# One product and one transpose for k, and another order of SyncE's turn, in a diagonal state-space kernel

## The chip, the cores and the metric

The kernel runs on one core of a Trainium2 chip. The metric is the device time of one execution in microseconds. The core has five engines with queues of their own: PE (TensorE), DVE (VectorE), ACT (ScalarE), POOL (GpSimd) and SP (SyncE), which only issues transfers. Sixteen DMA engines carry the transfers that SyncE and ScalarE issue.

## The reference, cut to what matters

x is (128 rows b, 128 channels h, 2048 steps t). First each row is multiplied by one of 16 matrices, then each channel goes through a long convolution with a kernel K made of 64 complex exponentials.

```
x = x + einsum('bct,bcd->bdt', x, weights[condition])       # x1
K[h,l] = 2 * Re( sum_n Cs[h,n] * exp(dtA[h,n] * l) )
y = causal_conv(x1 * mask, K)[..., :2048] + x1 * mask * D
out = x1 + y * mask
```

## The kernel before

**Tiling.** Time is cut into two segments of 1024 steps, and a segment into four chunks of 256. In a *row stage* PE multiplies a row b by its matrix (identity added), and ScalarE stores the result, x1, into `x1_dram`, a scratch in DRAM. 132 row halves are done ahead (all of segment 0, four of segment 1); the other rows of segment 1 are done between the channels of segment 0. Then come 128 channels of segment 0 and 128 of segment 1, one after another.

**One channel** (a body of PE's `channels`). x1 of the channel, (128 b x 1024 t), is loaded into `tile` and turned by eight transposes (L899) into u, kept as two halves u_hi and u_lo (fp32r). `drive` multiplies u by B and gives what each chunk adds to the state; `advance` (L954) carries the state over a chunk; `from_chunk` multiplies u by the Toeplitz matrix of K inside a chunk (t_hi, t_lo, toep) and `from_state` multiplies the state by E, the table of powers. VectorE takes y under the mask in two halves (`take_y`, L823), and SyncE stores the two halves to the output (`store_x2_half`).

**k, the subject of the change.** K's first 256 values for a channel are sum_n of a coefficient ck[n] and E[n, l]. `make_mats(k+3)`, in the body of channel k behind the third chunk, computes them three channels ahead. ck is broadcast over 128 columns, so the three products of halves (L917 to L919, `e_hi,ck` in the rows) give 128 equal rows of 256 values; then two plain fp32 products (L912) give B, from `e_mat` and `m_mat`. VectorE's `keep_k` (L787) takes 16 of the rows, adding 1 + D at one place, `halve_k` and `split_k` (L793, L798) split them into halves, and SyncE's `store_kernel` (L331) stores 16 copies, 72 KB, into `k_dram`. `load_toeplitz` (L341) reads them back with a skew, as three transfers t_hi, t_lo and toep, so that each partition gets its own shift. The 16 copies make the skew possible.

**What sets the order.** Every engine's order is written by hand, a turn per channel, with semaphores between engines. SyncE's turn k of segment 0 (`interleaved`) is: x1 of k+2, Toeplitz of k+1, a row, B of k+2, half 0 of the output of k, the edge state of k, the store of k's kernel values for channel k+3, half 1 of the output of k. SyncE issues in this order and stands at a wait until it is met, whatever is behind. Semaphore `k_stored` says that a store of k has landed; `x2_stored` that an output half has, so that its buffer `tile` can be loaded again.

Of the kernel before, what the change touches and what calls it, by code (L numbers as in the profile page):

```python
# [48 lines left out]
KROW = P + CHUNK  # L49
ROUND = 12582912.0  # L50
# [12 lines left out]
NCOL = NTRIG + 5  # L63
# [6 lines left out]
def s4d_program(nc, x, cond, length, weights, log_dt, c_in, log_a_real, a_imag, d_in, const_in, out):  # L70
# [5 lines left out]
    k_dram = nc.dram_tensor("k_scratch", (H, COPIES, 3 * KROW), fp32, kind="Internal").ap()  # L76
# [4 lines left out]
    with ctx:  # L81
# [8 lines left out]
        tile_r = [views.enter_context(nc.sbuf_tensor(f"tile_r{i}", [P, SEG], fp32r)) for i in range(SLOTS)]  # L90
        views.close()
        decay = sb("decay", [P, H, NEXP])
        decay_cols = decay[:, :, :].rearrange("p h k -> p (h k)")
        tile = [decay_cols[:, i * SEG:(i + 1) * SEG] for i in range(SLOTS)]
        row_x = [sb(f"row_x{i}", [P, SEG]) for i in range(SLOTS)]
# [25 lines left out]
        m_mat = [sb(f"m_mat{i}", [P, P]) for i in range(2)]  # L121
        r_mat = [sb(f"r_mat{i}", [P, P]) for i in range(SLOTS)]
        ck_all = sb("ck_all", [P, H, 2], fp32r)
        ck = [sb(f"ck{i}", [P, 2], fp32r) for i in range(SLOTS)]
        b_mat = [sb(f"b_mat{i}", [P, 2, 2, P], fp32r) for i in range(SLOTS)]
        b_hi, b_lo = [b[:, 0, :, :] for b in b_mat], [b[:, 1, :, :] for b in b_mat]
        k_rows = [sb(f"k_rows{i}", [COPIES, 3, KROW]) for i in range(2)]
# [39 lines left out]
        b_part = gen_bank[:, 0:CHUNK].rearrange("p (a n) -> p a n", a=2)  # L167
        k_part = gen_bank[:, CHUNK:2 * CHUNK]
# [3 lines left out]
        pads_zeroed = sem("pads_zeroed")  # L172
# [34 lines left out]
        k_made = sem("k_made")  # L207
        k_half = sem("k_half")
        k_ready = sem("k_ready")
        ck_split = sem("ck_split")  # L210
# [88 lines left out]
        def _(sp):  # L299
# [28 lines left out]
            def store_kernel(k, j):  # L328
                i = j % 2
                sp.wait_ge(k_ready, k + 1)  # L330
                sp.dma_start(k_dram[bass.ds(k, 1), :, :].rearrange("a s w -> (a s) w"), k_rows[i][:, :, :].rearrange("s n w -> s (n w)")).then_inc(k_stored[i], 16)  # L331

            def load_toeplitz(seg, k, j, gd):
# [4 lines left out]
                row = k_dram[bass.ds(k - seg * H, 1), 0:1, 0:1]  # L338
                for n, dst, first in ((1, t_hi[j][:, :].bitcast(fp32), 0), (2, t_lo[j][:, :].bitcast(fp32), 0), (0, toep[j][:, :], P)):
                    skewed = bass.AP(row.tensor, row.offset + (n * KROW + first), [[3 * KROW + P // COPIES, COPIES], [1, P // COPIES], [1, CHUNK - first]])  # L340
                    sp.dma_start(dst, skewed).then_inc(toep_loaded[j], 16)  # L341
# [27 lines left out]
            sp.wait_ge(pads_zeroed, 2)  # L369
            for k in range(2):  # L370
                store_kernel(k, k)
                store_b(k, k)
# [7 lines left out]
            store_kernel(2, 2)  # L380
# [5 lines left out]
            def interleaved(g, with_rows):  # L386
                for j in range(SLOTS):
# [22 lines left out]
                if isinstance(g, int) and g == GROUPS - 1:  # L410
# [19 lines left out]
        def _(pool):  # L430
# [8 lines left out]
            for i in range(2):  # L439
                pool.memset(k_rows[i][:, :, CHUNK:KROW], 0.0).then_inc(pads_zeroed, 1)  # L440
# [30 lines left out]
            link(pool.tensor_scalar(table[:, :, COL_DP], d_bc[:, :], 1.0, None, ALU.add))  # L471
            pool.wait_ge(ck_split, 1)

            def make_e(seg, k, j):

                if not (isinstance(k, int) and k < SLOTS):
                    pool.wait_ge(gen_made, k - 3 if seg == 0 else H)
                    pool.wait_ge(k_made, k - 3 if seg == 0 else H)
# [14 lines left out]
            for k in range(SLOTS):  # L493
                if k:
                    pool.wait_ge(e_ready, e_before(0, k))
                make_e(0, k, k)
# [33 lines left out]
        def _(act):  # L530
# [45 lines left out]
            def keep_parameters():  # L576
# [4 lines left out]
                nc.scalar.activation(ck_all[:, :, 0], bank[5][:, 0:P], ACT.Copy).then_inc(turned_kept, 1)  # L581
# [6 lines left out]
            def keep_b(k, j):  # L588
                act.wait_ge(gen_made, k + 1)
                act.wait_ge(k_made, k + 1)  # L590
# [56 lines left out]
            def channels(g, seg, with_rows):  # L647
                for j in range(SLOTS):
# [6 lines left out]
                    if third:  # L655
# [21 lines left out]
                    if seg == 1:  # L677
                        store_x2(k, j)
# [4 lines left out]
        def _(dve):  # L683
# [74 lines left out]
            v.tensor_tensor(ck_all[:, :, 1], bank[5][:, 0:P], ck_all[:, :, 0].bitcast(fp32), ALU.subtract).then_inc(ck_split, 1)  # L758
# [7 lines left out]
            def mats(seg, k, j):  # L766
# [7 lines left out]
                def pairs(dst, col):  # L774
                    return v.tensor_tensor(dst[:, :].rearrange("p (a n) -> p a n", a=2), halves[:, :].unsqueeze(1).to_broadcast([P, 2, N]),
                                           p[:, col:col + 2].unsqueeze(2).to_broadcast([P, 2, N]), ALU.mult)

                pairs(r_mat[j], COL_R).then_inc(mats_ready, 1)
                if seg == 0:
                    pairs(m_mat[i], COL_M).then_inc(mats_ready, 1)  # L780
# [9 lines left out]
            def halve_k(k, j):  # L790
                row = k_rows[j % 2]
                dve.wait_ge(k_made, k + 1)
                v.tensor_copy(row[:, 1, 0:CHUNK].bitcast(fp32r), row[:, 0, 0:CHUNK]).then_inc(k_half, 1)  # L793

            def split_k(k, j):
                row = k_rows[j % 2]
# [248 lines left out]
```

## Time and profile before

| | |
|---|---|
| median of 3 runs | 2318.2 us (2313.89 to 2321.25) |
| profiled execution | 2323.14 us, its span 2321.3 us |
| busy share: PE, DVE, ACT, POOL | 94%, 67%, 62%, 52% |
| mean granted clock of TensorE | 0.992 |
| mean traffic | 309 GB/s |

The span is from the first instruction to the last. Busy shares are of the span; they don't tell which wait ends last. A DMA share is the mean busy share of the sixteen engines. A landing is the time from a transfer's issue to its semaphore. Lines such as L341 are lines of the kernel before.

### The profile page before, as it was taken

The page shows a single profiled execution, that of the slowest core. Times are in us where ns is not written, and L with a number is a line of the kernel's source. Part 1 is how long each engine was busy: PE and PEld are TensorE (multiplying, and loading weights), DVE is VectorE, ACT ScalarE, POOL GpSimd, SP SyncE. Part 2 cuts the span into 40 slices and gives each one's busy share as a digit, 9 for nine tenths or more (in the row PEclk, how much of TensorE's full clock was granted, in tenths as well). Part 3 has the DMA queues.
Part 4 walks back from the last instruction along what each step waited for, and adds up shares of the span by engine and source line. Part 5 has one row for each costly group of instructions (what it writes and reads, how often), then busy time and mean ns, then how long its engine had stood idle before and what let it go on. Part 6 is the DMA issues. An engine that isn't in the chain of part 4 may idle for free.

```text
span 2321.3 us, 63005 instructions
## 1 busy us (share of the span) xinstructions
PE 2182.3 (94%) x15101; PEld 1892.2 (82%) x15101; DVE 1545.6 (67%) x3359; ACT 1435.1 (62%) x4107; POOL 1202.2 (52%) x1987
## 2 busy tenths in 40 slices
PE   6777878999999999999999999899999999999999
PEld 2222226889889899898888889799999999999999
DVE  4999204666666666666666666577777777777776
ACT  4556556677677677777777677455555555555554
POOL 0994505667666676677667666333333333333330
PEclk9999998999999999999999999999999999999999
DMA  9999998999999999999999999888888888888886
GB/s 334 420 414 370 398 373 309 311 324 336 311 329 328 322 333 328 325 332 330 329 316 328 317 323 317 248 263 262 264 262 257 262 271 263 256 259 269 266 264 222
DMA packets 355877, 716.28 MB, mean 309 GB/s; under 512 B 41602, under 2 KB 172932, under 8 KB 355844
## 3 DMA queue, kind: packets, MB, share of 16 engines
q1 hardware_dynamic: 300548, 514.55, 73.3%
q10 hardware_dynamic: 55296, 201.35, 21.4%
q8 instruction: 13, 0.21, 0.0%
q14 instruction: 20, 0.16, 0.0%
HBM read 395.92 MB, written 319.82 MB: 308 GB/s over the span
## 4 chain that ended last, share of the span: by engine, by line
PE 65%; DMA 17%; SPq 6%; issue 4%; ACTq 3%; DVE 2%; ACT 2%; POOL 0%; POOLq 0%; DVEq 0%
PE bank L917 14%; PE bank L918 13%; PE bank L919 13%; DMA toep<-k_scratch 10%; PE bank L962 8%; PE bank L954 8%; PE bank L899 6%; DMA row_x<-in_x 4%; PE bank L886 4%; SPq L341 2%; DMA x_scratch<-row_y 2%; PE bank L912 2%; DVE decay L823 2%; ACTq L541 2%; SPq L345 1%
## 5 line engine op out<-in xcount | busy, mean ns | idle before, releaser
L811 DVE TENSOR_TENSOR u_lo<-bank,u_hi 128x512 fp32r<-128x512 f32 x512 | 354.0, 691 | 236.7 <-ACT u_hi L617 228.0
L558 ACT ACTIVATE row_y<-bank 128x512 f32<-128x512 f32 x512 | 301.7, 589 | 215.8 <-PE bank L919 115.2
L510 POOL TENSOR_TENSOR x_lo<-row_x,x_hi 128x256 fp32r<-128x256 f32 x496 | 359.9, 756 | 142.7 <-ACT x_hi L550 110.9
L823 DVE COPY_PREDICATED decay<-mask,bank 128x512 f32<-128x512 uint8 x512 | 378.4, 739 | 80.0 <-PE bank L919 79.0
L962 PE MATMUL bank<-toep,u_odd 128*128 128x128 f32 x2048 | 393.4, 274 | 0.0
L917 PE MATMUL bank<-t_hi,u_hi 128*128 128x256 f32 x1024 | 360.6, 352 | 24.9 <-DMA toep<-k_scratch 24.2
L886 PE MATMUL bank<-row_x,w_sel 128*128 128x512 f32 x528 | 265.9, 632 | 88.6 <-DMA row_x<-in_x 47.7
L817 DVE TENSOR_TENSOR s_lo<-state,s_hi 128x128 fp32r<-128x128 f32 x768 | 299.0, 389 | 71.1 <-ACT s_hi L629 70.9
L483 POOL COPY par<-table 128x71 f32 (+1 forms) x256 | 62.7, 245 | 528.1 <-DVE e_lo L806 511.5
L486 POOL TENSOR_TENSOR outer<-par 128x256 f32<-128x256 f32 x512 | 310.9, 629 | 20.5
L962 PEld LDWEIGHTS bank<-toep,u_odd 128*128 128x128 f32 x2048 | 313.9, 189 | 0.0
L917 PE MATMUL bank<-e_hi,s_hi 128*128 128x256 f32 x896 | 306.3, 342 | 0.0
L886 PEld LDWEIGHTS bank<-row_x,w_sel 128*128 128x128 f32 x528 | 93.6, 195 | 258.2 <-ACT row_y L558 131.8
L617 ACT ACTIVATE u_hi<-bank 128x512 fp32r<-128x512 f32 x512 | 302.6, 591 | 0.0
L918 PE MATMUL bank<-t_lo,u_hi 128*128 128x256 f32 x1024 | 288.5, 282 | 0.0
L919 PE MATMUL bank<-t_hi,u_lo 128*128 128x256 f32 x1024 | 288.3, 282 | 0.0
L954 PE MATMUL bank<-state,r_mat 128*128 128x128 f32 x1280 | 281.8, 302 | 2.7 <-ACT state L626 1.3
L638 ACT ACTIVATE s_hi<-edge 128x128 fp32r<-128x128 f32 x128 | 39.8, 311 | 357.2 <-DVE decay L823 263.2
L629 ACT ACTIVATE s_hi<-state 128x128 fp32r<-128x128 f32 x768 | 238.7, 311 | 24.4
L918 PE MATMUL bank<-e_lo,s_hi 128*128 128x256 f32 x896 | 253.0, 282 | 0.0
L919 PE MATMUL bank<-e_hi,s_lo 128*128 128x256 f32 x896 | 252.6, 282 | 0.0
L917 PEld LDWEIGHTS bank<-t_hi,u_hi 128*128 128x128 f32 x1024 | 195.8, 191 | 62.1 <-DMA toep<-k_scratch 42.8
(140 smaller groups left out, 5201.6 us busy)
## 6 DMA issues: line engine op xcount, KB each, us to landing
row_x<-in_x SPq DMA_DIRECT2D x256, 512.0 KB, 7.5
x_scratch<-row_y ACTq DMA_DIRECT2D x256, 512.0 KB, 7.6
decay<-x_scratch SPq DMA_DIRECT2D x256, 512.0 KB, 6.1
out<-decay SPq DMA_DIRECT2D x256, 256.0 KB, 6.5
out<-decay ACTq DMA_DIRECT2D x128, 512.0 KB, 5.3
b_scratch<-b_mat SPq DMA_DIRECT2D x128, 256.0 KB, 8.3
t_hi<-k_scratch SPq DMA_DIRECT2D x256, 128.0 KB, 5.3
t_lo<-k_scratch SPq DMA_DIRECT2D x256, 128.0 KB, 5.0
```

What stands on the lines that cost most here:

```text
L486: pool.tensor_tensor(outer[:, n, :].rearrange("p (a b) -> p a b", b=LOW), par[j][:, p0:p0 + LOW].unsqueeze(2).to_broadcast([P, LOW, LOW]), ...
L510: last = pool.tensor_tensor(x_lo[i][:, cols], row_x[j][:, cols], x_hi[i][:, cols].bitcast(fp32), ALU.subtract)
L558: nc.scalar.activation(row_y[j][:, q * BANK:(q + 1) * BANK], from_bank[:, :], ACT.Copy).then_inc(row_taken, 1)
L617: nc.scalar.activation(u_hi[j % 2][:, 4 * q:4 * q + 4, :], blocks, ACT.Copy).then_inc(u_half, 1)
L811: v.tensor_tensor(u_lo[j % 2][:, blocks, :], t_bank[q][:, :].rearrange("s (k b) -> s k b", b=B), u_hi[j % 2][:, blocks, :].bitcast(fp32), ...
L823: v.copy_predicated(tile[j][:, cols], mask[:, seg * SEG + q * BANK:seg * SEG + (q + 1) * BANK], y_bank[q][:, :]).then_inc(y_taken, 1)
L886: mm(to_bank[:, :], w_sel[j][:, :], row_x[j][:, q * BANK:(q + 1) * BANK], start=True, stop=True).then_inc(row_made, 1)
L917: mm(to, w_hi, m_hi, start=start, stop=False, skip_group_check=True)
L918: mm(to, w_hi, m_lo, start=False, stop=False, skip_group_check=True)
L919: return mm(to, w_lo, m_hi, start=False, stop=stop, skip_group_check=True)
L954: mm(s_bank[j % 2][:, c * P:(c + 1) * P], r_mat[j][:, :], whole[:, :], start=False, stop=True, skip_group_check=True).then_inc(s_made, 1)
L962: mm(y[:, P:CHUNK], u_odd[i][:, c, :], toep[j][:, P - 1::-1], start=False, stop=True, skip_group_check=True)
```

## The change

k is now a 129th column of B's product. GpSimd puts ck into column 128 of `m_mat`; the two products (129 columns) then give B and, in their last columns, k as two columns of 128 values. `keep_k` adds (1 + D at one place, 0 elsewhere) and writes these two columns sixteen times into `k_cols`, in groups of three columns whose third stays zero; one transpose (`turn_k`) makes 48 rows of 128 values of them, and `split_k` writes the halves as 48 rows of 128. `turn_k(k+2)` and `split_k(k+2)` stand in the body of channel k, a channel after `make_mats`. `k_dram` gets another shape, (3, 48, 128) a channel. In SyncE's turn the store is now that of channel k+2 and stands last, and half 1 of the output of k-1 stands behind the Toeplitz loads. GpSimd's `make_e` waits for `gen_made` two channels later than before. In segment 1, halving and splitting E move towards the end of the turn on ScalarE and VectorE.

```diff
-        k_dram = nc.dram_tensor("k_scratch", (H, COPIES, 3 * KROW), fp32, kind="Internal").ap()
+        k_dram = nc.dram_tensor("k_scratch", (H, 3, KCOPIES, P), fp32, kind="Internal").ap()
...
             def interleaved(g, with_rows):
...
                     load_x1(then[0], k + 2, j2, then[2])
                     if after[0] == 0:
                         load_toeplitz(0, k + 1, j1, after[2])
                     if then[0] == 1:
                         load_toeplitz(1, k + 2, j2, then[2])
+                    if not (isinstance(k, int) and k == 0):
+                        store_x2_half(k - 1, j3, 1)
                     if with_rows and not (isinstance(g, int) and k + 3 >= B - AHEAD):
                         load_row(k + ROWS_FIRST + 3, j3, 1, k + AHEAD + 3)
...
-                    if third[0] == 0:
-                        store_kernel(k + 3, j3)
+                    if then[0] == 0:
+                        store_kernel(k + 2, j2)
+                if isinstance(g, int) and g == GROUPS - 1:
                     store_x2_half(k, j, 1)
...
                 if seg == 0:
-                    pool.tensor_copy(ck[j][:, :], ck_all[:, bass.ds(k, 1), :].rearrange("p a n -> p (a n)"))
+                    pool.tensor_copy(m_mat[j % 2][:, P:P + 1], ck_all[:, bass.ds(k, 1)])
...
             def keep_k(k, j):
-                i = j % 2
-                dve.wait_ge(gen_made, k + 1)
-                if not (isinstance(k, int) and k < 2):
-                    dve.wait_ge(k_stored[i], k * 8 - i * 8)
-                v.scalar_tensor_tensor(k_rows[i][:, 0, 0:CHUNK], delta[0:COPIES, CHUNK - 1::-1], par[j][0:COPIES, COL_DP:COL_DP + 1],
-                                       k_part[0:COPIES, :], ALU.mult, ALU.add).then_inc(k_made, 1)
+                dve.wait_ge(b_half, k + 1)
+                if isinstance(k, int) and k == 0:
+                    dve.wait_ge(pad_zeroed, 1)
+                else:
+                    dve.wait_ge(k_turned, k)
+                columns = k_cols[:, 0:KCOPIES].rearrange("p (s n) -> p s n", n=KROW // P)
+                v.tensor_tensor(columns[:, :, 0:2], k_part.unsqueeze(1).to_broadcast([P, COPIES, 2]),
+                                par[j][:, COL_DP:COL_DP + 2].unsqueeze(1).to_broadcast([P, COPIES, 2]), ALU.add).then_inc(k_kept, 1)
...
+            def split_k(k, j):
+                i, row = j % 2, k_rows[j % 2]
+                dve.wait_ge(k_turned, k + 1)
                 if not (isinstance(k, int) and k < 2):
                     dve.wait_ge(k_stored[i], k * 8 - i * 8)
+                v.tensor_copy(row[:, 1, :].bitcast(fp32r), k_turn).then_inc(k_half, 1)
+                v.tensor_copy(row[:, 0, :], k_turn)
                 dve.wait_ge(k_half, k + 1)
+                v.tensor_tensor(row[:, 2, :].bitcast(fp32r), k_turn, row[:, 1, :], ALU.subtract).then_inc(k_ready, 1)
...
-                split_mm(k_part, ck[j][:, 0:1].to_broadcast([P, P]), ck[j][:, 1:2].to_broadcast([P, P]), e_hi[j][:, :], e_lo[j][:, :], start=True, stop=True)
                 for p in range(2):
-                    ins = mm(b_part[:, p, :], e_mat[j][:, p * P:(p + 1) * P], m_mat[i][:, :], start=True, stop=True)
+                    ins = mm(gen_part[:, p, :], e_mat[j][:, p * P:(p + 1) * P], m_mat[i][:, :], start=True, stop=True)
                 ins.then_inc(gen_made, 1)
+            def turn_k(k, j):
+
+                pe.wait_ge(k_kept, k + 1)
+                pe.wait_ge(b_ready, k + 1)
+                nc.tensor.transpose(gen_bank[:, BANK - P:BANK].bitcast(fp32r), k_cols_r[:, :], eye_r[:, :]).then_inc(k_turned, 1)
```

SyncE, one turn of segment 0 before (`decay` is the memory that `tile` lies in; `x_scratch` is x1's scratch, `k_scratch` that of k, `b_scratch` that of B):

```order
L326 DMA decay<-x_scratch 128x1024 [waits x2_stored2]
L341 DMA t_hi<-k_scratch 128x1x256 [waits k_stored1]
L341 DMA t_lo<-k_scratch 128x1x256
L341 DMA toep<-k_scratch 128x1x128
L313 DMA row_x<-in_x 128x1024 [waits row_made]
L358 DMA b_scratch<-b_mat 128x512 [waits b_ready]
L345 DMA out<-decay 128x512 [waits y_taken]
L404 DMA edge_scratch<-edge 128x128 [waits s_ready]
L331 DMA k_scratch<-k_rows 16x1152 [waits k_ready]
L345 DMA out<-decay 128x512 [waits y_taken]
```

and the same turn now, with the first two rows of the next:

```order
L329 DMA decay<-x_scratch 128x1024 [waits x2_stored2]
L344 DMA t_hi<-k_scratch 128x1x256 [waits k_stored1]
L344 DMA t_lo<-k_scratch 128x1x256
L344 DMA toep<-k_scratch 128x1x128
L348 DMA out<-decay 128x512 [waits y_taken]
L316 DMA row_x<-in_x 128x1024 [waits row_made]
L361 DMA b_scratch<-b_mat 128x512 [waits b_ready]
L348 DMA out<-decay 128x512 [waits y_taken]
L408 DMA edge_scratch<-edge 128x128 [waits s_ready]
L334 DMA k_scratch<-k_rows 48x3x128 [waits k_ready]
L329 DMA decay<-x_scratch 128x1024 [waits x2_stored3]
L344 DMA t_hi<-k_scratch 128x1x256 [waits k_stored0]
```

The store of k has moved behind everything else of the turn, and the wait for `k_stored` that opens the next Toeplitz loads is now a wait for that very store; one output half has moved from the end to the middle.

PE, the body of a channel around `make_mats`, before:

```order
L962 MATMUL bank<-toep,u_odd 128x128
L917 MATMUL bank<-e_hi,ck 128x256 [waits e_split,b_ready,mats_ready,e_ready]
L918 MATMUL bank<-e_lo,ck 128x256
L919 MATMUL bank<-e_hi,ck 128x256
L912 MATMUL bank<-m_mat,e_mat 128x128 x2
L917 MATMUL bank<-e_hi,s_hi 128x256 [waits s_split]
```

and what stands in the body now, ahead of the turns of x1 and around `make_mats`:

```order
L977 MATMUL bank<-toep,u_odd 128x128
L928 MATMUL bank<-eye_r,k_cols_r 128x128 [waits b_ready,k_kept]
L909 MATMUL bank<-eye_r,tile_r 128x128 [waits u_ready,x1_loaded2]
...
L977 MATMUL bank<-toep,u_odd 128x128
L921 MATMUL bank<-m_mat,e_mat 128x129 [waits b_ready,k_ready,mats_ready,e_ready]
L921 MATMUL bank<-m_mat,e_mat 128x129
L932 MATMUL bank<-e_hi,s_hi 128x256 [waits s_split]
```

The three products with ck are gone, the two for B have a column more and also wait for `k_ready`, and one transpose stands ahead of the eight of x1.

## Rows read from the trace of the kernel before

**Rows 1.** Stretches of the row stage, segment 0, segment 1

```profile
core 0: us, PE busy (x) PEld busy (x) DVE busy (x) ACT busy (x) POOL busy (x), PEclk, DMA share, GB/s
100.00:300.00 200.00, 153.01 (x307) 53.27 (x306) 142.92 (x154) 112.06 (x229) 131.65 (x89) 0.98 1.01 397
460.00:1440.00 980.00, 959.55 (x7003) 874.63 (x7002) 658.54 (x1582) 694.03 (x1921) 676.59 (x1244) 1.00 1.03 326
1500.00:2300.00 800.00, 798.65 (x6426) 777.03 (x6426) 566.75 (x1234) 440.18 (x1479) 260.40 (x476) 1.00 0.86 263
```

**Rows 2.** Waits of all engines, 460 to 1440 us

```profile
engine line waited for: us in total, times, longest us
...
ACT b_mat L593 <- DVE k_rows L787: 113.3, 113, 1.0
...
PEld bank L917 <- DMA toep<-k_scratch: 38.4, 58, 1.7
...
PE bank L917 <- DMA toep<-k_scratch: 19.8, 45, 1.3
```

**Rows 3.** The page's part 4, the chain by line

```profile
PE bank L917 14%; PE bank L918 13%; PE bank L919 13%; DMA toep<-k_scratch 10%; PE bank L962 8%; PE bank L954 8%; PE bank L899 6%; DMA row_x<-in_x 4%; PE bank L886 4%; SPq L341 2%; DMA x_scratch<-row_y 2%; PE bank L912 2%; DVE decay L823 2%;
```

**Rows 4.** Line L341, the Toeplitz loads, 460 to 1440 us

```profile
L341 SPq DMA_DIRECT2D t_hi<-k_scratch x113: 542/584/946, 465.9 to 1437.7; - x113
```

**Rows 5.** Line L331, the store of k, 460 to 1440 us

```profile
L331 SPq DMA_DIRECT2D k_scratch<-k_rows x113: 330/418/769, 464.1 to 1435.7; - x113
...
DMA to landing us min/median/max: 4.5/6.5/7.7
```

**Rows 6.** Line L331, the store of k, the whole span

```profile
DMA to landing us min/median/max: 2.0/6.5/8.5
```

**Rows 7.** Timeline of SyncE's queue, one turn of segment 0

```profile
start us, us, engine line op out<-in xcount [idle before <-releaser]
...
1004.07 0.59 SPq L341 DMA_DIRECT2D t_hi<-k_scratch  x1
1004.86 0.55 SPq L341 DMA_DIRECT2D t_lo<-k_scratch  x1
1005.60 0.54 SPq L341 DMA_DIRECT2D toep<-k_scratch  x1
1006.44 0.35 SPq L313 DMA_DIRECT2D row_x<-in_x  x1
1007.05 0.36 SPq L358 DMA_DIRECT2D b_scratch<-b_mat  x1
1008.52 0.35 SPq L345 DMA_DIRECT2D out<-decay  x1
1009.13 0.48 SPq L404 DMA_DIRECT2D edge_scratch<-edge  x1
1009.87 0.48 SPq L331 DMA_DIRECT2D k_scratch<-k_rows  x1
```

**Rows 8.** Waits of SyncE's queue, 460 to 1440 us

```profile
SPq L345 <- DVE decay L823: 198.3, 125, 3.5
```

**Rows 9.** Timeline of PE, transposes and `make_mats`

```profile
1002.84 0.88 PE L899 MATMUL bank<-eye_r,tile_r 128*128 128x128 f32 x8
1003.57 0.45 PE L954 MATMUL bank<-state,r_mat 128*128 128x128 f32 x2
...
1005.84 0.36 PE L917 MATMUL bank<-e_hi,ck 128*128 128x256 f32 x1
...
1006.28 0.61 PE L912 MATMUL bank<-m_mat,e_mat 128*128 128x128 f32 x4
```

**Rows 10.** DMA issues, 460 to 1440 us: count, size, median landing

```profile
x_scratch<-row_y ACTq DMA_DIRECT2D x113, 512.0 KB, 7.7
out<-decay SPq DMA_DIRECT2D x226, 256.0 KB, 6.5
...
row_x<-in_x SPq DMA_DIRECT2D x112, 512.0 KB, 7.2
b_scratch<-b_mat SPq DMA_DIRECT2D x114, 256.0 KB, 8.3
...
k_scratch<-k_rows SPq DMA_DIRECT2D x113, 72.0 KB, 6.5
```

**Rows 11.** DMA issues, 1500 to 2300 us: count, size, median landing

```profile
edge<-edge_scratch SPq DMA_DIRECT2D x123, 64.0 KB, 3.7
```

More of the change, by code:

```diff
@@ L120, in s4d_program @@
         halves = sb("halves", [P, N])
-        m_mat = [sb(f"m_mat{i}", [P, P]) for i in range(2)]
+        m_mat = [sb(f"m_mat{i}", [P, P + 1]) for i in range(2)]
         r_mat = [sb(f"r_mat{i}", [P, P]) for i in range(SLOTS)]
-        ck_all = sb("ck_all", [P, H, 2], fp32r)
-        ck = [sb(f"ck{i}", [P, 2], fp32r) for i in range(SLOTS)]
+        ck_all = sb("ck_all", [P, H])
         b_mat = [sb(f"b_mat{i}", [P, 2, 2, P], fp32r) for i in range(SLOTS)]
         b_hi, b_lo = [b[:, 0, :, :] for b in b_mat], [b[:, 1, :, :] for b in b_mat]
-        k_rows = [sb(f"k_rows{i}", [COPIES, 3, KROW]) for i in range(2)]
+        k_rows = [sb(f"k_rows{i}", [KCOPIES, 3, P]) for i in range(2)]
         toep = [sb(f"toep{i}", [P, P]) for i in range(SLOTS)]
@@ L337, in load_toeplitz @@
                     sp.wait_ge(y_made, k * NQ - 3 * NQ)
-                row = k_dram[bass.ds(k - seg * H, 1), 0:1, 0:1]
+                row = k_dram[bass.ds(k - seg * H, 1), 0:1, 0:1, 0:1]
                 for n, dst, first in ((1, t_hi[j][:, :].bitcast(fp32), 0), (2, t_lo[j][:, :].bitcast(fp32), 0), (0, toep[j][:, :], P)):
-                    skewed = bass.AP(row.tensor, row.offset + (n * KROW + first), [[3 * KROW + P // COPIES, COPIES], [1, P // COPIES], [1, CHUNK - first]])
+                    skewed = bass.AP(row.tensor, row.offset + (n * KCOPIES * P + first), [[KROW + P // COPIES, COPIES], [1, P // COPIES], [1, CHUNK - first]])
                     sp.dma_start(dst, skewed).then_inc(toep_loaded[j], 16)
@@ L469, in _ @@
             link(pool.tensor_scalar(table[:, :, COL_R + 1], table[:, :, COL_P2 + HIGH - 1], -1.0, None, ALU.mult))
[L471 to L472 removed]
+            link(pool.tensor_scalar(d_bc[:, :], d_bc[:, :], 1.0, None, ALU.add))
+            link(pool.memset(table[:, :, COL_DP], 0.0))
+            link(pool.tensor_tensor(table[:, :, COL_DP + 1], d_bc[:, :], eye[:, P - 1:P].to_broadcast([P, H]), ALU.mult))
+            pool.memset(k_cols, 0.0).then_inc(pad_zeroed, 1)
             def make_e(seg, k, j):
                 if not (isinstance(k, int) and k < SLOTS):
[L477 to L478 removed]
+                    pool.wait_ge(gen_made, k - 1 if seg == 0 else H)
+                    pool.wait_ge(k_kept, k - 3 if seg == 0 else H)
                     pool.wait_ge(e_split, k - 3)
@@ L654, in channels @@
                         halve_edge(k, j, g)
-                    if third:
+                    if third and seg == 0:
                         halve_e(third[0], k + 3, j3)
@@ L677, in channels @@
                     if seg == 1:
+                        if third:
+                            halve_e(1, k + 3, j3)
                         store_x2(k, j)
@@ L774, in pairs @@
                 def pairs(dst, col):
-                    return v.tensor_tensor(dst[:, :].rearrange("p (a n) -> p a n", a=2), halves[:, :].unsqueeze(1).to_broadcast([P, 2, N]),
+                    return v.tensor_tensor(dst.rearrange("p (a n) -> p a n", a=2), halves[:, :].unsqueeze(1).to_broadcast([P, 2, N]),
                                            p[:, col:col + 2].unsqueeze(2).to_broadcast([P, 2, N]), ALU.mult)
-                pairs(r_mat[j], COL_R).then_inc(mats_ready, 1)
+                pairs(r_mat[j][:, :], COL_R).then_inc(mats_ready, 1)
@@ L836, in _ @@
                     split_e(2, 2)
+                if k < 2:
+                    split_k(k, k)
             for q in range(NQ):
@@ L844, in channels @@
                     after, third = later(g, j, seg, 1), later(g, j, seg, 3)
+                    then = later(g, j, seg, 2)
                     makes = third and third[0] == 0
@@ L849, in channels @@
                         mats(third[0], k + 3, j3)
+                    if third and seg == 0:
                         split_e(k + 3, j3)
                     split_s(seg, k, j, 1)
+                    if then and then[0] == 0:
+                        split_k(k + 2, (j + 2) % SLOTS)
                     if after:
@@ L861, in channels @@
                     if makes:
-                        halve_k(k + 3, j3)
+                        keep_k(k + 3, j3)
                         split_b(k + 3, j3)
-                        split_k(k + 3, j3)
+                    if third and seg == 1:
+                        split_e(k + 3, j3)
                     take_y(seg, k, j, 1)
@@ L972, in channels @@
                     k = g * SLOTS + j
-                    j1, j3 = (j + 1) % SLOTS, (j + 3) % SLOTS
-                    after, third = later(g, j, seg, 1), later(g, j, seg, 3)
+                    j1, j2, j3 = ((j + d) % SLOTS for d in (1, 2, 3))
+                    after, then, third = (later(g, j, seg, d) for d in (1, 2, 3))
                     drive(seg, k, j)
@@ L989, in channels @@
                             from_state(seg, k, j, c - 1)
+                        if c == 0 and then and then[0] == 0:
+                            turn_k(k + 2, j2)
                         if c == 0 and after:
@@ L996, in channels, with second_matrices @@
                     from_state(seg, k, j, NCH - 1)
-            row_groups(pe, rows, None, turn_parameters, None, None, lambda: make_mats(0, 0), lambda: make_mats(1, 1))
+            def second_matrices():
+                pe.wait_ge(eye_made, 1)
+                pe.wait_ge(pad_zeroed, 1)
+                turn_k(0, 0)
+                make_mats(1, 1)
+            row_groups(pe, rows, None, turn_parameters, None, None, lambda: make_mats(0, 0), second_matrices)
+            turn_k(1, 1)
             make_mats(2, 2)
```

48 lines of the change are left out of this document (18 added, 30 removed).

## The prediction

> **What bounds the kernel now.** I read the stages first. Three of them share the span: the row stage, segment 0 with one channel after another, and segment 1. In the view of stretches, segment 0 has PE busy for 959.55 of 980 us and, at the same time, a DMA share of 1.03, all sixteen engines full; the row stage has a full DMA too, but moves 397 GB/s where segment 0 moves 326; in segment 1 PE is busy for 798.65 of 800 us and the DMA share is 0.86 [rows 1]. So segment 1 belongs to PE, and in segment 0 two resources lie close together. Which of them ends last there is told by the waits: PE and its weight loads stand 38.4 + 19.8 us in that stretch, and all of it for the Toeplitz pieces [rows 2]; the chain of work that ended last runs through that load for 10% of the span and through SyncE's issue of it for 2% more [rows 3]. SyncE issues t_hi 113 times from 465.9 to 1437.7, so one channel takes 971.8/112 = 8.68 us [rows 4]. Take the 58.2 us of PE's waits away, 58.2/113 = 0.51, and PE alone would need some 8.2.
>
> How late the DMA runs is seen in the landings: a store of k (72 KB) is issued and lands 6.5 us later in the middle, never in under 4.5, in this stretch [rows 5], while over the whole kernel the quickest took 2.0 [rows 6]. So some 4.5 us of it are a queue of other transfers. SyncE issues a channel's ten transfers one by one, 0.6 to 0.85 us apart [rows 7]. It has slack: it stands 198.3 us (1.75 per channel) until VectorE has taken a half of y [rows 8].
>
> **The change, part by part.**
>
> *PE.* Removed per channel: three products over 256 columns. They begin at 1005.84, and B's products begin at 1006.28 [rows 9]; that is 0.44 us, of which a part is the turn from one type to the other, so 0.35 to 0.44. Added: a column on two products of 128, under 1% of what they take, and one transpose; eight of them take from 1002.84 to 1003.57, 0.09 each [rows 9]. Net 0.26 to 0.35 off PE, in segment 0 alone: 128 channels, 33 to 45 us if nothing else held the channel. But the thing that PE waits for at the edge is the Toeplitz load, and with the DMA full a shorter PE body is first of all a longer wait for it. I count the gain at nothing in the forecast; it is the whole of the third rival.
>
> *VectorE and ScalarE.* The three k operations over 16 x 256 become one over 128 x 32 and three over 48 x 128, and ScalarE no longer waits for k before it keeps B (113.3 us in the stretch, 1.0 a channel [rows 2]). Both engines have room in segment 0: 658.54 and 694.03 of 980 us [rows 1]. Nothing. Should this cover fail, the next to be late would be u's halves and so PE's drive; the new operations, at the old ones' size, would cost a few tenths per channel.
>
> *The store of k.* The same 72 KB leave as 144 rows of 512 bytes, not 16 of 4.6 KB. No row prices a row of 512 bytes by itself; the stage that uses pieces from 512 bytes up moves 326 GB/s and the one with rows of 4 KB 397 [rows 1]. Bounds: 0, and as if the store halved in speed, 72 KB/326 GB/s = 0.2 us of a full DMA per channel. I take 0.1, inside the next term.
>
> *Where the store of k stands.* This is the term that decides. Before, the last thing but one in turn k is the store of channel k+3, and the load of Toeplitz k+1 in the next turn waits for a store that was issued two turns earlier. That wait is free: it names no microsecond in SyncE's waits [rows 8]. After, k becomes rows only in the next turn (the transpose), so turn k ends with the store of channel k+2, and turn k+1 opens with x1 and then the Toeplitz pieces of exactly k+2. SyncE issues the store, issues x1, and then stands until that store has landed. Behind it in its queue wait the three pieces, half 1 of the output, the next row, B, half 0, the edge and the next store of k: everything. So SyncE's turn has a length of its own now: from t_hi's issue to the issue of the next store, plus that store's landing L. The issues, from [rows 7]: t_hi to t_lo 0.79, to toep 0.74, to what follows 0.84, half 1 inserted 0.6, row to B 0.61, B to half 0 0.6 if it needn't wait, half 0 to edge 0.61, edge to the store 0.74: 5.53 us. The turn is 5.5 + L.
>
> L has no row under the new order. It is not the 6.5 of today, since SyncE's standing empties its own queue each turn; and not the 2.0 of an idle queue, since right ahead of the store go half 1 (256 KB), row (512), B (256), half 0 (256), edge (64) [rows 10, 11]. With the store's own 72 that is 1416 KB, 1.45 MB: 4.4 us at the stage's 326 GB/s, 3.65 at the row stage's 397. Half 1 goes out 3.15 us before the store. With 1.8 us of start and completion (the 2.0 less its own bytes) L = 1.8 + 4.4 - 3.15 = 3.1; at the quicker rate 2.3; and if ScalarE's row store (512 KB [rows 10], 1.6 us) falls in between, 4.7. The nearest row of a transfer of this size behind a queue that is not always full is the edge's load in segment 1: 64 KB, 3.7 us [rows 11]. I take 3.6, both working and row. The turn is then 9.1 us against 8.68: **+0.42 us** over the 126 channels whose loads come out of the loop, +53, and 2 us for the first pair, whose store and transpose now come behind the row stage. The bounds are L = 2.0 (7.5: no stall from this) and L = 6.5 (12.0: +420 us; it would need a queue that this wait itself empties).
>
> The Trainium skill, DMA: Bandwidth & Descriptors, section Anatomy of one DMA, puts a transfer at about 2.0 us plus its bytes at 436 GB/s, most of the 2.0 being the receipt of the write; the quickest store here agrees (2.0). By it alone L would be 2.2, the turn 7.7, and there would be no loss. The same page's Rules for kernel authors say to issue a DMA early and wait for it late, which is what the new order gives up.
>
> *The half of y.* Half 1 of the output moves from turn k's end to turn k+1, so SyncE no longer stands for VectorE there, part of the 1.75 us per channel [rows 8]. That gain is what the 5.5 already assumes: no wait for either half. x1 now waits for a half that was issued some 3.2 us before the store of k, not a turn before; it lands before the store does, so this wait lies under L.
>
> *Segment 1* changes its order on VectorE and ScalarE only, behind waits for y; PE has 1.35 us of idle in 800 [rows 1]. Nothing, bounds -3 and +3.
>
> **Sum**: 53 + 2 = +55 us on the profiled execution's 2323.1 gives 2378; that execution lies 4.9 above the median of the runs, so the median should be 2318.2 + 55 = **2373**.
>
> **The rivals.** One channel more or less is small; the rate of segment 0 decides all of them.
>
> 1. The forecast, SyncE's turn sets the rate at 8.85 to 9.6 us: +20 to +115. Chance 0.55, own range 2338 to 2433.
> 2. L stays nearer to what the stage shows today: at its least, 4.5 [rows 5], the turn is 10.0 and the time 2318 + 126 x 1.32 = 2484. For it: the row store, and every small row in the store of k. Against: the queue in front has been emptied. Chance 0.10 for everything above 9.6.
> 3. The other side: PE's gain is had. If L is at most 3.1, SyncE's turn (8.6) is no longer than today's, and then the DMA must carry a channel's 2.83 MB (8.68 us at 326 GB/s) in less time than it does. The row stage's 397 [rows 1] says that the engines can do more with other pieces, and x1's and the Toeplitz loads leave without standing for VectorE. At PE's own new length, 8.2 less 0.3 = 7.9, the sum is -0.78 x 126 = -98: 2220, and the DMA would have to move 358 GB/s; halfway, 8.3, it is -48: 2270. Against it: the DMA share of 1.03 with a queue that never falls under 4.5 us. Chance 0.17 for anything faster.
> 4. SyncE's wait hides under the full DMA, and the rate stays at 8.65 to 8.8 (0.1 for the smaller rows): 2314 to 2333. By the skill's 2.0 us this is where it would end, or in rival 3. Chance 0.18, half of it within 7 us of before.
>
> A measurement of this kernel tells about 0.3%, 7 us. Slower by more: 0.55 + 0.10 + 0.09; same 0.09; faster 0.17. The range leaves out the slowest part of 2 and the fastest part of 3: 2295 to 2440.
>
> **What would show it.** In SyncE's own waits a new entry for the Toeplitz line, for the store of k, about 2 us a channel, and the one for VectorE's halves nearly gone. t_hi's issues 9.1 us apart. The store of k landing in 3 to 4 us, the DMA share of segment 0 below 1.0. PE waiting about 1 us a channel for the Toeplitz pieces. Segment 1 as before. Wrong would be: issues under 8.6 us apart, or SyncE's standing short because the store lands in 2.5.

## The result and the profile after

The changed kernel takes 2537.24 us in the median of four runs (2530.59 to 2539.6), the kernel before on the same chip 2319.72: a ratio of 1.0919, interval 1.0884 to 1.0953. It is slower, as forecast, but by 217 us where 55 were forecast, and outside the range.

The stretches of the row stage, segment 0 and segment 1, of after, to be read against [rows 1] (columns as there; segment 0 is longer, so the stretch is too):

```profile
100.00:300.00 200.00, 153.07 (x309) 53.04 (x308) 144.05 (x155) 113.25 (x231) 129.48 (x83) 0.99 1.01 402
460.00:1640.00 1180.00, 981.98 (x6631) 881.50 (x6630) 626.72 (x1660) 694.35 (x1879) 649.28 (x1218) 0.94 0.80 264
1720.00:2500.00 780.00, 768.73 (x6381) 762.63 (x6381) 570.55 (x1226) 440.54 (x1476) 271.27 (x484) 1.00 0.90 270
```

In segment 0 PE is busy for 83% (98% before), the DMA share is 0.80 (1.03) and the traffic 264 GB/s (326): two resources that were both near full now both have gaps. What they stand for is told by the waits of SyncE's queue, of after, 460 to 1640 us, against [rows 8]:

```profile
SPq L344 <- DMA k_scratch<-k_rows: 425.7, 110, 4.3
```

VectorE's entry is gone, and in its place SyncE stands 3.9 us in each of 110 turns for the store of k. PE, which in the kernel before stood 0.2 us a channel for the Toeplitz pieces (19.8 in all [rows 2]), now stands 1.8:

```profile
PE bank L932 <- DMA toep<-k_scratch: 198.0, 110, 2.8
```

The Toeplitz load's issues and landings, then the landing of the store of k (L334) and, in the page's chain by line, what share of the chain it has:

```profile
L344 SPq DMA_DIRECT2D t_hi<-k_scratch x110: 573/574/590, 469.4 to 1633.0; - x110
...
DMA to landing us min/median/max: 2.2/2.6/3.4
```

```profile
L334 SPq DMA_DIRECT2D k_scratch<-k_rows x111: 331/332/674, 464.4 to 1638.4; - x111
...
DMA to landing us min/median/max: 4.7/5.1/5.7
```

```profile
DMA k_scratch<-k_rows 24%; SPq L344 9%; PE bank L932 5%; PE bank L934 4%; PE bank L933 4%; SPq L348 4%; DMA decay<-x_scratch 4%; DMA row_x<-in_x 4%; DMA out<-decay 3%; PE bank L896 3%; PE bank L977 3%; PE bank L969 3%; PE bank L909 3%; SPq 
```

A channel takes (1633.0 - 469.4)/109 = 10.67 us against 8.68 [rows 4], and the store lands in 5.1 us. Note that the Toeplitz pieces themselves land quicker than before (2.6 against a median of 5.7 for the same line): the queue is short, they are just issued late. One turn in SyncE's timeline, of after, against [rows 7]:

```profile
1002.32 0.58 SPq L344 DMA_DIRECT2D t_hi<-k_scratch  x1
1003.09 0.55 SPq L344 DMA_DIRECT2D t_lo<-k_scratch  x1
1003.83 0.54 SPq L344 DMA_DIRECT2D toep<-k_scratch  x1
1004.62 0.38 SPq L348 DMA_DIRECT2D out<-decay  x1
1005.32 0.35 SPq L316 DMA_DIRECT2D row_x<-in_x  x1
1005.94 0.34 SPq L361 DMA_DIRECT2D b_scratch<-b_mat  x1
1006.56 0.33 SPq L348 DMA_DIRECT2D out<-decay  x1
1007.15 0.33 SPq L408 DMA_DIRECT2D edge_scratch<-edge  x1
1007.67 0.41 SPq L334 DMA_DIRECT2D k_scratch<-k_rows  x1
1008.75 0.35 SPq L329 DMA_DIRECT2D decay<-x_scratch  x1
1012.92 0.59 SPq L344 DMA_DIRECT2D t_hi<-k_scratch  x1
```

From t_hi to the store 5.35 us, all issues and no wait; from the store to the next t_hi 5.25, all wait but for x1's issue.

Where the 215 us between the two profiled executions lie is seen in the outputs' issues, SyncE's for segment 0 and ScalarE's for segment 1, first of before and then of after:

```profile
L345 SPq DMA_DIRECT2D out<-decay x256: 332/349/654, 383.7 to 1490.1; - x128
L633 ACTq DMA_DIRECT2D out<-decay x128: 338/344/372, 1492.0 to 2318.2; - x128
```

```profile
L348 SPq DMA_DIRECT2D out<-decay x256: 332/351/1252, 379.4 to 1726.8; - x128
L638 ACTq DMA_DIRECT2D out<-decay x128: 338/344/378, 1731.5 to 2532.9; - x128
```

The start -4, segment 0 from 1106.4 to 1347.4 (+241), the passage +3, segment 1 from 826.2 to 801.4 (**-25**). The last was not in the forecast.

### The profile page after: what moved, and what is told of

It reads as the page before. It is cut to its first block, busy times and chain, and to the rows that moved or that the text cites. A ratio compares the mean times of both kernels' runs of the same rounds, so it can differ in the third digit from the quotient of the medians.

```text
span 2536.0 us, 62757 instructions
## 1 busy us (share of the span) xinstructions
PE 2199.9 (87%) x14845; PEld 1906.0 (75%) x14845; DVE 1531.3 (60%) x3486; ACT 1452.0 (57%) x4107; POOL 1191.4 (47%) x1988
## 4 chain that ended last, share of the span: by engine, by line
DMA 38%; PE 25%; SPq 20%; issue 9%; ACT 3%; ACTq 2%; DVE 2%; POOL 0%; POOLq 0%; DVEq 0%
DMA k_scratch<-k_rows 24%; SPq L344 9%; PE bank L932 5%; PE bank L934 4%; PE bank L933 4%; SPq L348 4%; DMA decay<-x_scratch 4%; DMA row_x<-in_x 4%; DMA out<-decay 3%; PE bank L896 3%; PE bank L977 3%; PE bank L969 3%; PE bank L909 3%; SPq L316 2%; SPq L408 2%
## 5 line engine op out<-in xcount | busy, mean ns | idle before, releaser
L932 PE MATMUL bank<-t_hi,u_hi 128*128 128x256 f32 x1024 | 378.8, 370 | 220.4 <-DMA toep<-k_scratch 220.4
L932 PEld LDWEIGHTS bank<-t_hi,u_hi 128*128 128x128 f32 x1024 | 204.4, 200 | 274.4 <-DMA toep<-k_scratch 213.4
L977 PE MATMUL bank<-toep,u_odd 128*128 128x128 f32 x2048 | 405.7, 281 | 0.0
L621 ACT ACTIVATE u_odd<-bank 128x256 f32<-128x256 f32 x512 | 190.1, 371 | 316.1 <-PE bank L909 316.0
L977 PEld LDWEIGHTS bank<-toep,u_odd 128*128 128x128 f32 x2048 | 327.7, 197 | 0.0
L825 DVE TENSOR_TENSOR s_lo<-state,s_hi 128x128 fp32r<-128x128 f32 x768 | 251.9, 328 | 96.9 <-ACT s_hi L634 92.8
L487 POOL COPY par<-table 128x72 f32 (+1 forms) x256 | 62.5, 244 | 508.2 <-DVE e_lo L814 491.8
L933 PE MATMUL bank<-t_lo,u_hi 128*128 128x256 f32 x1024 | 297.8, 291 | 0.0
L934 PE MATMUL bank<-t_hi,u_lo 128*128 128x256 f32 x1024 | 296.6, 290 | 0.0
L486 POOL COPY m_mat<-ck_all 128x1 f32 (+1 forms) x128 | 23.9, 187 | 496.5 <-PE bank L921 496.4
```

Source lines behind the costliest of these rows:

```text
L932: mm(to, w_hi, m_hi, start=start, stop=False, skip_group_check=True)
L933: mm(to, w_hi, m_lo, start=False, stop=False, skip_group_check=True)
L934: return mm(to, w_lo, m_hi, start=False, stop=stop, skip_group_check=True)
L977: mm(y[:, P:CHUNK], u_odd[i][:, c, :], toep[j][:, P - 1::-1], start=False, stop=True, skip_group_check=True)
```

## The experiments

Each is compared with the kernel before, run beside it (its medians were 2308 to 2316). "A channel" is the distance of t_hi's issues in 460 to 1400 us, where before has 8.69 and the changed kernel 10.69.

| kernel | median us | ratio (interval) | a channel | store of k lands | seg. 0 / seg. 1 |
|---|---|---|---|---|---|
| early_store | 2298.78 | 0.9936 (0.9913 to 0.9959) | 8.80 | 5.2 | 1116 / 798 |
| before_wait | 2483.83 | 1.0758 (1.0719 to 1.0798) | 10.05 | 5.0 | 1272 / 824 |
| before_seg1 | 2284.7 | 0.9891 (0.986 to 0.9922) | 8.63 | 6.4 | 1103 / 801 |
| after_seg1_old | 2547.43 | 1.1025 (1.0991 to 1.1059) | 10.57 | 5.0 | 1336 / 823 |
| after_small_row | 2359.91 | 1.0215 (1.0165 to 1.0266) | 9.23 | 3.4 | 1175 / 801 |
| after_row_last | 2395.47 | 1.0369 (1.0318 to 1.0421) | 9.48 | 3.6 | 1206 / 806 |
| early_half_end | 2259.53 | 0.9789 (0.9749 to 0.9828) | 8.32 | 4.9 | 1062 / 803 |
| early_small_row | 2217.95 | 0.9601 (0.9541 to 0.966) | 8.03 | 3.8 | 1032 / 801 |
| after_half_end | 2460.64 | 1.0656 (1.06 to 1.0711) | 10.04 | 4.9 | 1271 / 798 |
| after_row_first | 2537.9 | 1.099 (1.091 to 1.107) | 10.60 | 4.5 | 1339 / 804 |
| before_seg1_dve | 2311.57 | 1.0009 (0.9989 to 1.0028) | 8.55 | 6.3 | 1091 / 820 |

**The store of k early (early_store).**

```diff
                     if not (isinstance(k, int) and k == 0):
                         store_x2_half(k - 1, j3, 1)
+                    if then[0] == 0:
+                        store_kernel(k + 2, j2)
...
-                    if then[0] == 0:
-                        store_kernel(k + 2, j2)
                 if isinstance(g, int) and g == GROUPS - 1:
```

> The changed kernel with one issue moved: SyncE stores k right behind half 1 of the output, in the middle of its turn, not last. Theory (SyncE stands for a store that it has just issued, and its turn is its issues plus that landing): the store has some 4 us of other issues behind it before the Toeplitz loads need it, so SyncE's 425.7 us of standing for k_scratch fall under 60, t_hi's issues come 8.3 to 8.8 us apart instead of 10.7, and the time is 2280 to 2340. Rival (the longer path of k over VectorE, PE and back, or the 144 small rows of the store, is what costs): the order of the issue changes little, 2480 or more.

As the theory had it. The store lands in 5.2 us as before, but nobody stands for it; moving this one issue takes 238 us off the changed kernel. It is then 0.6% faster than the kernel before, but not by segment 0, where a channel takes 8.80 against 8.69: the gain is segment 1's (798 against 826 us), and its cause is in before_seg1 below. SyncE's waits, 460 to 1400 us:

```profile
SPq L329 <- DMA out<-decay: 86.0, 82, 2.8
SPq L348 <- DVE decay L831: 22.5, 22, 1.5
SPq L344 <- DMA k_scratch<-k_rows: 6.1, 11, 0.9
```

**The wait alone (before_wait).** In the kernel before, `load_toeplitz` waits for another store:

```diff
             def load_toeplitz(seg, k, j, gd, store=None):
-                if seg == 0:
+                if store:
+                    if isinstance(k, int) and k == 1:
+                        sp.wait_ge(k_stored[1], 16)
+                    sp.wait_ge(k_stored[store[0] % 2], store[1] * 32 + (store[0] // 2 + 1) * 16)
+                elif seg == 0:
...
-                        load_toeplitz(0, k + 1, j1, after[2])
+                        load_toeplitz(0, k + 1, j1, after[2], (j2, then[2]) if then[0] == 0 else None)
```

> The kernel before, with nothing changed but one wait: ahead of the Toeplitz loads SyncE waits also for the store of k issued last (channel k+2, at the end of the turn before), which it doesn't need. k is computed and stored as before, in 16 rows of 4.6 KB. Theory: the turn is 4.9 us of issues plus the landing of that store; at the 5.1 us seen in the changed kernel 10.0 us, so 2318 + 126 x 1.3 = 2480, and 2440 to 2540. Rival (small rows make the landing long): the landing is 3.5 us or less, the turn stays at 8.7 and the time under 2350. Rival (the new path of k costs, not the wait): 2320.

2483.83: the wait alone, with the old products, the old rows of 4.6 KB and half 1 at its old place, costs 168 us. SyncE's waits and the landing, same stretch:

```profile
SPq L345 <- DMA k_scratch<-k_rows: 263.9, 93, 3.8
SPq L349 <- DVE decay L827: 6.1, 5, 2.0
```

```profile
k_scratch<-k_rows SPq DMA_DIRECT2D x94, 72.0 KB, 5.0
```

Sixteen large rows land in 5.0 us, 144 small ones in 5.1 and 5.0: the size of the rows does not make the landing long. The closest pair is this run and after_half_end below, which has the small rows in the same order of SyncE's turn: 5.0 and 4.9 us, 10.05 and 10.04 a channel.

**Segment 1's order (before_seg1, after_seg1_old, before_seg1_dve).** The first adds to the kernel before, the second takes from the changed one, the third adds only the second half of:

```diff
-                    if third:                             # ScalarE, at its turn's start
+                    if third and seg == 0:
                         halve_e(third[0], k + 3, j3)
...
                     if seg == 1:                          # ScalarE, at its end
+                        if third:
+                            halve_e(1, k + 3, j3)
                         store_x2(k, j)
...
                     if third:                             # VectorE, at its start
                         mats(third[0], k + 3, j3)
+                    if third and seg == 0:
                         split_e(k + 3, j3)
...
+                    if third and seg == 1:                # VectorE, between the halves of y
+                        split_e(k + 3, j3)
                     take_y(seg, k, j, 1)
```

> The kernel before with the change's new order in segment 1 alone: ScalarE halves E at the end of its turn, VectorE splits it behind the first half of y. The changed kernel's segment 1 took 806 us against 828. Theory (this order frees the start of the turn, so the edge's and the first state's halves are ready earlier): 2318 - 22 = 2296. Rival (the gain comes from elsewhere, as from where the segments meet): 2318, within 5.

> The changed kernel with segment 1's order of before. Theory as for the kernel before with the new order: 2537 + 22 = 2559. Rival (the gain is not this order's): 2537, within 5.

> The kernel before with only VectorE's half of segment 1's new order (E is split behind the first half of y); ScalarE halves E at the start of its turn as before. With both halves it was 2285. Theory (in each turn of segment 1 PE's second product with the state starts some 0.2 us late, since ScalarE halves E, 0.40 us, ahead of keeping that state): VectorE's half alone gains nothing, 2310 to 2320. Rival (VectorE's split of E ahead of the first state's split is what is late): 2285 to 2295.

The order is worth 1.1% in the kernel before (segment 1 from 826 to 801 us) and as much in the changed one (1.1025 against 1.0919; 823 against 801); VectorE's half alone is worth nothing. The forecasts were 2296 and 2559; measured were 2284.7 and 2547.43. That the changed kernel's median rises by only 10 us, halfway to the rival, is not segment 1's doing: there the old order costs 22 us, and segment 0 came out 11 us shorter in that execution. PE's timeline at the start of a channel shows where the time goes. Of one channel of before, then of before_seg1:

```profile
1802.97 0.88 PE L899 MATMUL bank<-eye_r,tile_r 128*128 128x128 f32 x8
1803.92 0.49 PE L954 MATMUL bank<-state,r_mat 128*128 128x128 f32 x2
```

```profile
1801.24 0.88 PE L904 MATMUL bank<-eye_r,tile_r 128*128 128x128 f32 x8
1801.96 0.45 PE L959 MATMUL bank<-state,r_mat 128*128 128x128 f32 x2
```

The product with the state starts 0.95 us behind the transposes in the one and 0.72 in the other. In the mean over some 95 channels of each kernel (1520 to 2240 us) it is 0.82 and 0.72, and behind the second product with the state the distance has grown to 2.34 against 2.12; a channel takes 6.47 us against 6.27, and 0.2 us in each of 128 channels are the 25. With VectorE's half alone the means are those of before (0.82, 2.33, 6.47). The view counts PE as busy in both, so no wait shows; only the distance of starts does. That it is ScalarE's halving of E in front of the state's keeping fits all three runs, but ScalarE's half alone wasn't tried: VectorE would stand at its turn's start for what ScalarE makes at the end of its own, and ScalarE, by way of PE, for VectorE.

**What the landing is made of (after_small_row, after_row_last, after_row_first).** Short forms of the edits, each to the changed kernel. With the small row, 112 of the 128 channels of that row aren't loaded, and part of the output is left out:

```diff
-                        load_row(k + ROWS_FIRST + 3, j3, 1, k + AHEAD + 3)
+                        load_row(k + ROWS_FIRST + 3, j3, 1, k + AHEAD + 3, 16)       # after_small_row: channels 0 to 15 only
...
                     if then[0] == 0:
                         store_kernel(k + 2, j2)
+                    load_row(...)                                                    # after_row_last: moved here
...
+                    load_row(...)                                                    # after_row_first: moved here
                     if not (isinstance(k, int) and k == 0):
                         store_x2_half(k - 1, j3, 1)
```

> The changed kernel, but the row that SyncE loads in each turn of segment 0 is loaded for 16 of its 128 channels only (64 KB for 512; so the rest of that row keeps old values, and part of the output is not the reference's). It stands ahead of the store of k. Theory A (the landing is the bytes ahead of the store): 448 KB fewer at the 326 GB/s of segment 0 before are 1.4 us, so the landing falls from 5.1 to 3.7, the turn from 10.7 to 9.3 and the time from 2537 to 2365. Theory B (it is a start and completion longer than the 1.8 us that I took, whatever the size): 4.6 or more, 10.2 a turn, 2475 or more.

> The changed kernel with the row's load moved from ahead of the store of k to right behind it, all bytes kept. Theory (what is ahead of the store makes the landing): the landing is 3.7 or less, the turn 4.8 us from t_hi to the store and 3.7 more, 8.5, at the limit of the full DMA 8.7; 2300 to 2340. Rival (a landing takes 5 us here whatever is ahead): 4.8 + 5.1 = 9.9 a turn, 2430.

> The changed kernel with the row's load issued ahead of half 1 of the output, not behind it; the bytes ahead of the store of k are the same. Theory A (in the changed kernel the DMA runs dry for about 0.8 us behind half 1, since the row's data take some 2 us from their issue to flow; started 0.6 earlier, the gap closes and the landing falls to 4.5): 10.1 a turn, 2470. Theory B (only the bytes ahead count): the landing stays at 5.1, the turn at 10.7, 2537 within 10.

With the small row the landing falls to 3.4 and the time to 2359.91, where theory A had 3.7 and 2365. With the row behind the store it is 3.6, as expected (3.7 or less), but the rate isn't: a channel takes 9.48 and not 8.7, and the time, 2395.47, lies between the theory's 2340 and the rival's 2430. SyncE's waits of after_row_last, 460 to 1400 us:

```profile
SPq L344 <- DMA k_scratch<-k_rows: 103.0, 97, 2.3
SPq L329 <- DMA out<-decay: 67.2, 53, 3.9
SPq L348 <- DVE decay L831: 49.5, 39, 2.6
```

The wait for k shrinks from 3.9 to 1.0 a turn. Of the other two, x1's wait for an output half (0.7 a turn) lies under the landing: from the store to the next t_hi are 3.8 us in the mean, near the landing of 3.6. What exceeds the expected turn lies ahead of the store: from t_hi to the store are 5.7 us in the mean where 4.8 were expected, 0.5 of it the wait for y, the rest issues that take longer.

In after_row_first the same is complete: the landing falls to 4.5, as A had it, and the time stays at 2538, as B had it, though not for B's reason. SyncE's waits:

```profile
SPq L329 <- DMA out<-decay: 153.2, 88, 2.8
SPq L344 <- DMA k_scratch<-k_rows: 104.5, 89, 1.7
```

x1 now stands 1.7 us a turn for half 1, issued 0.6 us later than before, but this too lies under the landing: the mean from the store to the next t_hi is 4.54 us, and 5.31 in the changed kernel. The mean from t_hi to the store went the other way, from 5.38 to 6.06. It is SyncE's own issues that take longer, the edge's above all (0.74 us in the mean for 0.33). Two lines of after_row_first, against the edge and the store of after above:

```profile
1007.60 0.81 SPq L408 DMA_DIRECT2D edge_scratch<-edge  x1
1008.59 0.87 SPq L334 DMA_DIRECT2D k_scratch<-k_rows  x1
```

So a landing can be shortened to no effect: 0.77 us came off it, and 0.68 was added to the issues in front of it. Why they take longer isn't shown. The hole that A spoke of is there. Stretches of a turn of the changed kernel, behind half 1's data and then behind the row's start:

```profile
1006.40:1007.60 1.20, 1.14 (x11) 1.15 (x12) 0.15 (x2) 0.00 (x0) 1.20 (x2) 1.00 0.28 51
1009.60:1012.80 3.20, 3.20 (x27) 3.11 (x27) 2.05 (x5) 1.99 (x6) 1.58 (x4) 1.00 1.05 396
```

The row is issued at 1005.32 and the DMA share is 0.28 from 1006.4 to 1007.6; later the engines are full at 396 GB/s.

**Half 1's place (early_half_end, after_half_end).** `store_x2_half(k, j, 1)` goes back to the end of the turn, behind the edge in early_store and behind the late store in the changed kernel:

```diff
-                    if not (isinstance(k, int) and k == 0):
-                        store_x2_half(k - 1, j3, 1)
...
+                    store_x2_half(k, j, 1)
                 if isinstance(g, int) and g == GROUPS - 1:
-                    store_x2_half(k, j, 1)
```

> The kernel with the early store of k, and half 1 of the output back at the end of the turn as in the kernel before; so of the change's order in segment 0 only the later store of k's place differs from before. In early_store SyncE stood 86 us for half 1 of two channels before, at x1. Theory (in segment 0 the DMA is full, whatever SyncE's order is): a channel takes 8.6 to 8.7 us, as with the old k; together with segment 1's gain 2285 to 2300. Rival (SyncE's standing at x1 was the cost, and PE's shorter body is now had): 8.1 to 8.3 a channel, 2225 to 2250.

> The changed kernel with half 1 of the output issued at the end of the turn, behind the store of k, as before; the store stays late. It fills the four cases of (store early or late) x (half 1 in the middle or at the end). Theory (the late store costs by its landing): still about 5 us of landing, of which half 1's issue and x1's cover a part; with the 4.75 us of the other issues 9.9 a turn, 2440, and 2410 to 2480. Rival (the place of half 1 is what costs): back to 8.7 or less, under 2330.

After_half_end: 2460.64, as expected. Early_half_end: a channel takes 8.32 us, under what my theory of a full DMA allowed (8.6 to 8.7) and near the rival's 8.3; the time, 2259.53, lies 10 us above the rival's range. The DMA share and the traffic, 460 to 1400 us:

```profile
460.00:1400.00 940.00, 922.22 (x6779) 846.49 (x6778) 670.80 (x1694) 704.78 (x1918) 679.05 (x1232) 1.00 1.01 339
```

The share is 1.01 and the engines move 339 GB/s. The four cases stand thus: store late, 10.69 (half in the middle) and 10.04 (at the end); store early, 8.80 and 8.32. Early_half_end beats both kernels.

**Less work for the DMA (early_small_row).** The early store and the small row together.

> The kernel with the early store of k, and the small row (16 of 128 channels, so that part of the output is not the reference's): the DMA carries 448 KB less per channel. Theory (the full DMA sets segment 0's rate): the rate falls to PE's own, 8.3 less the 0.35 of the removed products, 7.9 to 8.1 a channel; 2299 - 0.7 x 126 = 2210. Rival (SyncE's order or VectorE sets it): 8.5 or more, 2275 or more.

8.03 a channel and 2217.95 (2210 expected): PE's own rate, with its waits for the Toeplitz load gone (2.5 us in the whole stretch).

## Why the prediction was right in sign and wrong in size

- **The term that decides** was the right one, and its form too: the turn is SyncE's issues plus the landing of the store it has just issued. The issues are 5.35 us, forecast 5.5. The wait alone, added to the kernel before, gave 168 us, and the early issue took 238 away.
- **The landing L was mis-sized**: 5.1 us, forecast 3.6, and the turn 10.67 for 9.1; 126 times the missing 1.57 is 198 us. The working was L = (start and completion) + (bytes ahead at 326 GB/s) - (half 1 to the store). Put the four measured kernels into it, with the median time from the first issue behind the Toeplitz pieces to the store (3.06, 3.1, 3.25, 3.54): 5.1 + 3.06 - 4.45 = 3.7; small row, 3.4 + 3.1 - 3.04 = 3.5; row last, 3.6 + 3.25 - 2.84 = 4.0; row first, 4.5 + 3.54 - 4.45 = 3.6. The two other kernels with the late wait have 1160 KB, 3.64 us, from the row on: after_half_end 4.9 + 2.4 - 3.64 = 3.7, before_wait 5.0 + 2.4 - 3.64 = 3.8. The failed step is the 1.8 us of start and completion, taken from the quickest landing of the whole kernel [rows 6]: in its place the six kernels have 3.5 to 4.0. The edge's landing of 3.7 in segment 1 [rows 11], the other ground for my 3.6, was too short as well.
- **What the 3.5 to 4.0 are made of** is open; that they are start and completion is not shown. The working also had the engines full from half 1's issue on. Two stretches of the turn of after shown above, from half 1's issue to the store's and from there to its landing:

```profile
1004.62:1007.67 3.05, 1.85 (x15) 1.41 (x14) 1.61 (x6) 1.35 (x4) 2.43 (x4) 1.00 0.56 166
1007.67:1012.77 5.10, 5.10 (x42) 4.87 (x41) 3.44 (x10) 3.84 (x11) 2.32 (x6) 1.00 0.98 329
```

- In the first the engines move 0.51 MB at 166 GB/s and not 0.99 at 326; the missing 0.48 MB are worth 1.5 us. But in one turn of after_row_first, from 1005.1 to 1008.6, they are full in front of the store (share 1.05, 348 GB/s), and its remainder is 3.6 all the same. Both stretches together move 2.19 MB, where the working counted 1.45: other bytes flow in the same time, x1's for one, issued right behind the store. ScalarE's row store, the ground for rival 2, goes out only 2.8 us behind the store of k in the median. How much belongs to each wasn't tried.
- By the Trainium skill's figure (DMA: Bandwidth & Descriptors, Anatomy of one DMA), which that section gives for transfers that GpSimd issues, there would have been no loss at all; these runs do not agree with using it for SyncE's store behind others, which landed in 5.1 us.
- **L's upper rows were near**: the least landing in the stretch, 4.5 [rows 5], was rival 2, which I gave 0.10. The changed kernel's least is 4.7. What the stretch itself showed was the better guide than the working.
- **PE's shorter body counted as nothing**: true for the changed kernel, whose PE stands; false as a statement on the DMA. With the store early and half 1 at the end a channel takes 8.32, against 8.63 in the kernel before with the same segment 1: 0.31 less, in the 0.26 to 0.35 that I had worked out for PE. PE's busy time per channel fell by as much: 922.15 us over 108.9 channels are 8.47, 922.22 us over 113 are 8.16. The three kernels with the old segment 0 have 8.69, 8.63 and 8.55, so the gain is known to about 0.1, and no run takes the products away alone; that it is theirs is likely, not shown. The 8.2 for PE alone added PE's waits and its weight loads', which overlap (PE is idle for 20.45 us of the stretch in all [rows 1]); in early_small_row, where it waits for next to nothing, a channel takes 8.03, not 7.9. The share of 1.03 [rows 1] did not mean that 326 GB/s was all; 339 went through at 1.01.
- **Half of y**: in the changed kernel it lies under L, as forecast. It isn't free once the store is early (86.0 us at x1, 8.80 against 8.32).
- **Segment 1** was forecast at -3 to +3 because PE showed 1.35 us idle in 800 [rows 1]. It gained 25. PE was shown as busy, and 0.2 us per channel of late starts lay inside that.
- **The small rows** of the store: forecast at up to 0.2 us; no run shows any cost.

In short: +241 from the late store (less what half 1's new place and PE's products do inside it), -25 from segment 1's order.

## What to carry to other kernels

When an in-order queue waits for a transfer that it issued itself shortly before, the whole queue's turn becomes its issues plus that landing, as it did here (10.67 us a turn for 8.68); look for the distance, in issues, between each store and the wait for it, and keep a good part of a turn between them. Price such a landing by what the same stretch shows for that transfer, not by an idle queue's; here its least, 4.5, came nearest to the 5.1 measured. A DMA share near 1 and a PE busy near 100% are no proof of a bound: take the distance of starts, and test by an edit that needs less of the one.

## What the runs showed of the hardware

TensorE's granted clock: in the changed kernel's segment 0 it is 0.94 in the mean (1.00 before), where PE stands 1.8 us per channel. In after_row_first one stretch shows a fall: PE is idle from 1006 to beyond 1008, and then, while it works again, the clock goes to 0.50, the 1.2 GHz level:

```profile
1006.00:1008.00 2.00, 0.00 (x0) 0.00 (x0) 1.09 (x3) 0.50 (x3) 1.90 (x3) 1.00 1.16 356
1009.00:1010.00 1.00, 1.00 (x13) 1.00 (x11) 0.31 (x2) 0.04 (x1) 0.13 (x1) 0.84 1.01 391
1010.00:1013.00 3.00, 3.00 (x14) 2.81 (x13) 1.91 (x5) 2.18 (x6) 0.00 (x0) 0.50 0.72 202
```

What this costs wasn't measured apart; the changed kernel and after_row_first, with 0.94 and 0.93 in 460 to 1400 us, have nearly the same turn (10.69 and 10.60), which tells little, as the clocks are so close.
